# Gate rows by a DRAM detour instead of row products on TensorE (adaLN layer, one core)

## The chip, the cores and the metric

The kernel runs on one core of a Trainium2 chip. The metric is the device time in microseconds. Engines: TensorE (PE, with its weight loads as PEld), VectorE (DVE), ScalarE (ACT), GpSimd (POOL) and SyncE (SP), which issues nearly all transfers here.

## The reference, cut to what matters

```
x: (2, 2048, 512) f32;  c: (2, 512);  wmod: (512, 6*512)
mod = (silu(c) @ wmod).reshape(2, 6, 1, 512)
sa, ca, ga, sb, cb, gb = mod[:, 0..5]
ga = (2*(ga >= 0) - 1) * max(|ga|, 0.25)          # gb the same
h = layernorm(x) * (1 + ca) + sa
Q = relu(rope(h @ W_Q)); H = tanh(Q + hh_b)
n = group_norm(H) * gn_w + gn_b                   # 32 groups of 16 channels in each row
x = x + ga * reshape(transpose(n))                # (T, C) read as (C, T), then reshaped to (T, C)
h = layernorm(x) * (1 + cb) + sb
x = x + gb * ffn(h)                               # silu(h @ lut[gate].T) * (h @ lut[up].T) @ lut[down].T
```

The gates `ga` and `gb` are 512 numbers for each of the two batches. They are wanted in two forms: as columns, one channel to a partition (`vec[:, GA]`, 128 partitions x 4 chunks x 2 batches), and as rows, all 512 channels alike in every partition (`gaB`, `gbB`: 128 x 2 x 512).

## The kernel before, in words

Every engine has its own program, written out by hand; they meet at semaphores. Tokens go in blocks of 512 (`BLK`), four to a batch (`NB`). Ahead of the loop TensorE makes the modulation vectors: `mod_vec(sections)` multiplies 128x128 pieces of `wmod` (f32) with the two columns of `silu(c)`, 16 products of 2 columns for a section, which the profile records as 32 matmuls; `mod_row(s, banks)` multiplies with one column of `silu(c)` broadcast, so that all 128 rows of the result are alike, 8 products of 512 columns for a section (16 records). VectorE's `gate_of` makes the sign and floor of 0.25 out of either, in four operations.

A block `attn_block(q)` of batch 0 is, on TensorE: `project` (48 products with W_Q), two `sum_chunk`, `transpose_x` of the next x block, `sum_chunk`, `sum_chunk`, `transpose_g` of the scaled H. The `sum_chunk` products turn one-hot masks of the FFN's indices (`masks` on VectorE, `half_idx` on ScalarE) into FFN weights; ScalarE takes them out (`summed_out`) into `w_all`, where the pieces of `wmod` lie until they are overwritten. VectorE runs rope, centring, layer norm statistics (`stats`), the group scale (`group_scale`) and the residual (`residual`). ScalarE runs `norm`, `affine`, `tanh`, `square`. GpSimd makes the low halves of the f16 pairs (`split_lo`) and adds the bias rows by an accumulating transfer (`add_bias_rows`). Blocks 0 to 2 of batch 0 are alike, but block NB-2 = 2 has `mod_vec((SB, CB))` between its last two `sum_chunk`, and block 3 (`last`) has `mod_row(GB, QY)` ahead of its `transpose_g`. After that come six more chunks, the layer norms of the first two FFN blocks, and from about 268 us on the FFN of batch 0 with the rest of the weight building, then batch 1 in the same manner without any of the above.

What hangs on the gate rows: `make_bias(b)` on ScalarE multiplies `gaB[:, b]` with the four columns of `gn_b` (four operations), SP stores that (`store_bias`) to `bias_dram`, and GpSimd adds it to the residual rows. `gbB` is first read by `down_out`, at the end of the FFN's first group.

SP's program is one queue of issues in written order, each of which may first wait for a semaphore:

```
load_idx(w = 2, 3)
q = 0: store_bias(0) | load_x(1), load_rows(1) | load_idx(4..7) | store of x2 block 0
q = 1, 2: load_x(q+1), load_rows | load_idx x4 | store of x2 block q
q = 3: load_idx x3 | store_bias(1) | four stores of x2 | wait x2_out, load_x (first FFN block) | load_idx(19) ...
```

Of the kernel before, what the change touches and what calls it, by code (L numbers as in the profile page):

```python
# [28 lines left out]
F32 = mybir.dt.float32  # L29
# [67 lines left out]
def build(nc, x, wq, hh_b, gn_w, gn_b, lut, idx, c_t, wmod, cos, sin, out):  # L97
    x2_dram = nc.dram_tensor("x2_dram", (BATCH, NB, P, A * C), F32, kind="Internal").ap()
    bias_dram = nc.dram_tensor("bias_dram", (BATCH, P, K * C), F32, kind="Internal").ap()
    x_toks = x.rearrange("b (m a p) n -> b m p a n", p=P, a=A)  # L100
# [3 lines left out]
    with ExitStack() as ctx:  # L104
        def sb(name, shape, dt):
            return ctx.enter_context(nc.sbuf_tensor(name, shape, dt))
# [32 lines left out]
        vec = sb("vec", [P, 5, K, BATCH], F32)  # L139
# [61 lines left out]
        silu_c = sem("silu_c"); vec_mm = sem("vec_mm"); row_mm = sem("row_mm")  # L201
        vec_ready = sem("vec_ready"); row_ready = sem("row_ready")
# [31 lines left out]
        def _(sp):  # L234
# [57 lines left out]

            for q in range(NB):
                if q == 0:
                    store_bias(0)
                if q + 1 < NB:
                    load_x(x_toks[0, q + 1], q + 1)
                    reach(sp, x2_out, 16 * q)
                    load_rows((q + 1) % 2, rows_of_block(0, q + 1))
# [3 lines left out]
                if last:  # L303
                    store_bias(1)
# [160 lines left out]
        def _(act):  # L465
# [96 lines left out]
            act.wait_ge(row_ready, 1)  # L562
# [121 lines left out]
        def _(dve):  # L684
# [81 lines left out]
            def group_scale(n, b, masks_par=None):  # L766
# [3 lines left out]
                rsqrt(gs[:, 1], gs[:, 2], gs[:, 3], masks_par)  # L770
                r = gs[:, 3].rearrange("p (a g) -> p a g", a=A)
# [147 lines left out]
            vps = bank(QY[1])[:, 0:5 * K * BATCH].rearrange("p (s k b) -> p s k b", s=5, k=K)  # L919
# [14 lines left out]

            def gates_of_attn():

                dve.wait_ge(vec_mm, 2)
                flat = lambda t: t.rearrange("p k b -> p (k b)")
                step(gate_of(flat(vec[:, GA]), flat(gate_ps[:, GA]), gs[:, 3, 0:K * BATCH],
                             gs[:, 3, K * BATCH:2 * K * BATCH]))  # L940
                for b in range(BATCH):
                    dve.wait_ge(row_mm, b + 1)
                    step(gate_of(gaB[:, b], bank(GU[b]), hd[:, 0], hd[:, 1]))
                    ins = v.memset(col[:, 14:15], 0.0)  # L944
                ins.then_inc(row_ready, 1)
# [5 lines left out]
            def scales_of_ffn():  # L951

                dve.wait_ge(vec_mm, 3)
                v.tensor_copy(vec[:, SB], vps[:, SB])
                v.tensor_scalar(vec[:, CB], vps[:, CB], 1.0, None, ALU.add).then_inc(vec_ready, 1)
# [38 lines left out]
            for b in range(BATCH):  # L994
                dve.wait_ge(row_mm, BATCH + b + 1)
                step(gate_of(gbB[:, b], bank(QY[b]), hd[:, 0], hd[:, 1]))


# [72 lines left out]
        def _(pe):  # L1071
# [106 lines left out]
            def mod_row(s, banks):  # L1178
                if banks is QY:
                    pe.wait_ge(q_taken, A * NB)  # L1180
                pe.wait_ge(mod_in[s], 16)
                for b in range(BATCH):
                    for k in range(K):
                        ins = nc.tensor.matmul(bank(banks[b]), cT[:, k, b:b + 1].broadcast_to((P, P)),
                                               mod_w[s][:, k], start=k == 0, stop=k == K - 1)
                    ins.then_inc(row_mm, 1)

# [5 lines left out]
            mod_row(GA, GU)  # L1193
# [3 lines left out]
            def attn_block(q, last=False, scales=False):  # L1197
# [4 lines left out]
                if last:  # L1202
                    mod_row(GB, QY)
                    transpose_g(q, q)
                else:
                    transpose_x(q + 1, q)
                sum_chunk(w + 2, 0)
                if scales:
                    mod_vec((SB, CB))
# [4 lines left out]
            pe.wait_ge(row_ready, 1)  # L1214
# [112 lines left out]
```

## Time and profile before

| | |
|---|---|
| device time, 3 runs | 1064.23 to 1067.11 us, median 1066.49 |
| the profiled execution | 1066.71 us, span 1064.9 us |
| busy: PE, PEld, DVE, ACT, POOL | 90%, 44%, 56%, 39%, 16% of the span |
| mean granted TensorE clock | 0.958 |
| HBM | 64.50 MB read, 18.87 MB written |

A busy share is an average over stages with different limits: the first 270 us, where the change lies, alternate between the engines, while the later part is nearly all TensorE. In rows of the timeline the first number is the start in us from the span's start, the second the duration; "x16" counts records, and the bracket tells how long the engine was idle before it and who ended that. An SPq row is the issue of a transfer, not its flight.

### The profile page before, as it was taken

Reading aid. Unit: us, or ns where it says so; the run is one execution under the profiler, and the core shown is the slowest. Engines: PE = TensorE matmul, PEld = TensorE weight load, DVE = VectorE, ACT = ScalarE, POOL = GpSimd, SP = SyncE. Lnnn points to the kernel's source line nnn. Section 1 sums busy time; section 2 is a strip of 40 time slices with the busy share of each in tenths; the row PEclk is TensorE's granted clock in tenths of the full one; section 3 lists DMA queues with packets and bytes.
Section 4 is the critical chain, followed back from the end, with each engine's and each line's share of the span. In section 5 each row is a group of like instructions: output and inputs, shape, how many; then the busy total and the mean of one; then the engine's idle time right before and its main releaser. Section 6 shows DMA issues by size and latency. Waiting matters only on the chain.

```text
span 1064.9 us, 13246 instructions
## 1 busy us (share of the span) xinstructions
PE 962.3 (90%) x4480; PEld 467.2 (44%) x4480; DVE 597.5 (56%) x1384; ACT 416.8 (39%) x626; POOL 170.2 (16%) x151
## 2 busy tenths in 40 slices
PE   5869569986888988999998989999999999999998
PEld 5534326434333433444444444444444444444443
DVE  5599995886588873333887876432222432222312
ACT  2365864458565642225543532331222422222200
POOL 3111202003466641112202200110000001000000
PEclk9989887988899999999999999999999999999999
DMA  8668363270101011234135114222000113000011
GB/s 291 218 172 217 74 182 71 68 238 1 38 22 30 20 56 73 79 109 119 34 124 145 35 57 147 81 79 89 0 0 0 51 40 109 0 0 0 1 40 40
DMA packets 33738, 83.91 MB, mean 79 GB/s; under 512 B 2976, under 2 KB 2976, under 8 KB 30368
## 3 DMA queue, kind: packets, MB, share of 16 engines
q1 hardware_dynamic: 32544, 75.00, 21.4%
q0 software_dynamic: 1152, 8.39, 4.2%
q8 instruction: 22, 0.36, 0.1%
q14 instruction: 20, 0.16, 0.0%
HBM read 64.50 MB, written 18.87 MB: 78 GB/s over the span
## 4 chain that ended last, share of the span: by engine, by line
PE 68%; DVE 16%; ACT 7%; issue 6%; DMA 2%; SPq 1%; POOL 1%; ACTq 0%; DVEq 0%
PE ps L1127 27%; PE ps L1161 22%; PE ps L1094 7%; PE ps L1116 4%; PE ps L1082 2%; DVE R L820 2%; PE ps L1139 2%; ACT w_all L532 2%; PE ps L1174 2%; DVE hid L798 1%; DMA w_all<-wmod_dram 1%; DVE hd L829 1%; ACT R L541 1%; PE ps L1106 1%; ACT h L480 1%
## 5 line engine op out<-in xcount | busy, mean ns | idle before, releaser
L1127 PE MATMUL ps<-h,w_all 128*128 128x512 f16 x1920 | 424.8, 383 | 19.1 <-DVE hd L829 16.4
L1127 PEld LDWEIGHTS ps<-h,w_all 128*128 (+1 forms) x1920 | 188.7, 99 | 252.6 <-issue 19.9
L1161 PE MATMUL ps<-w_all,hid 128*128 128x512 f16 x1056 | 231.2, 381 | 4.7 <-DVE w_all L1011 4.7
L1161 PEld LDWEIGHTS ps<-w_all,hid 128*128 128x128 f16 x1056 | 103.6, 98 | 129.6 <-DVE w_all L1011 5.2
L829 DVE SCALAR_TENSOR_TENSOR hd<-ps,col,sg 128x512 f32<-128x512 f32 x80 | 59.9, 749 | 149.3 <-ACT sg L502 149.3
L502 ACT ACTIVATE sg<-ps,col 128x512 f32<-128x512 f32 x80 | 54.6, 683 | 181.8 <-PE ps L1127 181.5
L854 DVE SCALAR_TENSOR_TENSOR hd<-ps,col,gbB 128x512 f32<-128x512 f32 x32 | 24.0, 751 | 148.4 <-PE ps L1161 148.2
L517 ACT ACTIVATE hid<-hd 128x512 f32 (+1 forms) x88 | 55.2, 630 | 113.4 <-DVE hd L829 100.2
L407 POOL TENSOR_TENSOR h<-h,h 128x512 f16<-128x512 f32 x32 | 37.2, 1183 | 389.5 <-ACT h L487 389.5
L1094 PE MATMUL ps<-WQ,work 128*128 128x512 f16 x384 | 89.1, 394 | 4.0 <-DVE col L944 3.1
L1116 PE MATMUL ps<-hid,w_all 128*128 128x512 f16 x352 | 87.8, 412 | 4.6 <-ACT w_all L532 4.6
L470 ACT ACTIVATE xa<-xa,ls 128x512 f32<-128x512 f32 x60 | 44.0, 805 | 109.1 <-DVE ls L727 109.1
L407 POOL TENSOR_TENSOR work<-h,work 128x512 f16<-128x512 f32 x32 | 40.7, 1292 | 228.1 <-ACT work L487 228.1
L847 DVE TENSOR_TENSOR hid<-hd,hid 128x512 f32 (+1 forms) x66 | 45.3, 691 | 50.9 <-ACT hid L517 50.9
L798 DVE TENSOR_SCALAR hid<-hid 128x1024 f16<-128x1024 f16 x176 | 70.6, 464 | 4.3 <-PE ps L1116 2.5
L1082 PE MATMUL ps<-ident,xa 128*128 128x128 f32 x240 | 37.9, 311 | 38.1 <-ACT h L480 27.2
L480 ACT ACTIVATE h<-ps,vec 128x512 f32<-128x512 f32 x64 | 48.3, 776 | 54.7 <-PE ps L1082 37.6
L1094 PEld LDWEIGHTS ps<-WQ,work 128*128 128x128 f16 x384 | 38.5, 101 | 53.0 <-issue 12.4
L532 ACT ACTIVATE w_all<-ps 64x512 f32 (+1 forms) x88 | 52.1, 592 | 23.2 <-PE ps L1116 22.1
L1116 PEld LDWEIGHTS ps<-hid,w_all 128*128 128x128 f16 x352 | 37.3, 106 | 52.4 <-issue 17.9
L1082 PEld LDWEIGHTS ps<-ident,xa 128*128 128x128 f32 x240 | 31.5, 160 | 45.6 <-ACT h L480 30.8
L1174 PE MATMUL ps<-cT,w_all 128*128 128x2 f32 x160 | 30.4, 327 | 10.7 <-DMA w_all<-wmod_dram 10.7
(110 smaller groups left out, 833.8 us busy)
## 6 DMA issues: line engine op xcount, KB each, us to landing
R<-x_dram SPq DMA_DIRECT2D x16, 1024.0 KB, 6.6
xa<-x_dram SPq DMA_DIRECT2D x15, 1024.0 KB, 5.9
hid<-idx_dram SPq DMA_DIRECT2D x44, 256.0 KB, 6.9
R<-bias_dram POOLq DMA_DIRECT2D x8, 1024.0 KB, 8.1
out_dram<-R SPq DMA_DIRECT2D x32, 256.0 KB, 2.2
x_dram<-R SPq DMA_DIRECT2D x7, 1024.0 KB, 5.1
w_all<-wmod_dram SPq DMA_DIRECT2D x6, 1024.0 KB, 15.2
h<-idx_dram SPq DMA_DIRECT2D x11, 256.0 KB, 2.6
```

What stands on the lines that cost most here:

```text
L407: nc.gpsimd.tensor_tensor(lo[:, k], h32[:, k % 2], hi[:, k], ALU.subtract).then_inc(lo_ready, 1)
L480: nc.scalar.activation(h32[:, k % 2], bank(banks[k % len(banks)]), ACT.Identity, bias=vec[:, shift, k, b:b + 1], scale=vec[:, scale, k, b: ...
L502: nc.scalar.activation(sg[:, s], bank(GU[2 * s]), ACT.Silu, scale=c_is).then_inc(silu_ready, 1)
L517: nc.scalar.activation(hid[0][:, bass.ds((j * S + s) * BLK, BLK)], hd[:, s], ACT.Copy) \
L532: ins = nc.scalar.activation(W[h][rows, bass.ds(w * BLK, BLK)], bank(GU[2 * par + half])[h * HALF:(h + 1) * HALF], ACT.Copy)
L798: ins = v.tensor_scalar(onehot[par][:, v_], idx16[par], float(v_), None, ALU.is_equal)
L829: v.scalar_tensor_tensor(hd[:, s], bank(GU[2 * s + 1]), c_kappa, sg[:, s], ALU.mult, ALU.mult) \
L1082: ins = nc.tensor.transpose(bank(banks[k % len(banks)])[:, a * P:(a + 1) * P], x_[:, a, k * P:(k + 1) * P], ident[:])
L1094: ins = nc.tensor.matmul(bank(QY[a % 2]), hq[hp][:, k, a * P:(a + 1) * P], WQ[wp][:, k], start=(k == 0 and i == 0), stop=(k == K - 1 and i ...
L1116: ins = nc.tensor.matmul(bank(GU[2 * par + half]), diag[:, v_], onehot[par][:, v_, half], start=v_ == 0, stop=v_ == V - 1)
L1127: ins = nc.tensor.matmul(bank(GU[2 * s + t]), W[wp][:, bass.ds(at, P)], h2[hp][:, s, k], start=(k == 0 and i == 0), stop=(k == K - 1 and i ...
L1161: ins = nc.tensor.matmul(bank(QY[par]), hid[hp][:, bass.ds(at, P)], W[wp][:, w_at:w_at + BLK], start=(j == 0 and i == 0), stop=(j == J - 1 ...
```

## The change

Both gates are made as columns only. The 8 row products of GA before block 0, the 8 of GB in block 3 and the wide `gate_of` on `gaB` and `gbB` (four operations of 128x512 for each batch) go. GB gets 16 column products in `mod_vec((SB, CB, GB))`, and its `gate_of` runs over 8 columns. The rows come by a detour: SP stores the 128x8 columns element by element to `gate_dram` (8 x 128, transposed on the way), waits for that, and loads each batch's 512 numbers back into all 128 partitions, as 128 x 4 pieces of 512 bytes.

```diff
+    gate_dram = nc.dram_tensor("gate_dram", (2, K * BATCH, P), F32, kind="Internal").ap()
...
+            def store_gates(i, s):
+
+                sp.wait_ge(gates_ready, i + 1)
+                sp.dma_start(gate_dram[i].rearrange("n p -> p n"), vec[:, s].rearrange("p k b -> p (k b)"),
+                             allow_slow_non_contiguous=True).then_inc(gates_out, 16)
+
+            def load_gate_rows(i, tile):
+                sp.wait_ge(gates_out, 16 * (i + 1))
+                for b in range(BATCH):
+                    sp.dma_start(tile[:, b].rearrange("p (k n) -> p k n", k=K),
+                                 gate_dram[i].rearrange("(k b) p -> b k p", b=BATCH)[b].partition_broadcast(P)) \
+                      .then_inc(row_in[i], 16)
+
+            store_gates(0, GA)
+            load_gate_rows(0, gaB)
             for q in range(NB):
                 if q == 0:
                     store_bias(0)
+                if q == NB - 1:
+                    store_gates(1, GB)
...
                 if last:
+                    load_gate_rows(1, gbB)
                     store_bias(1)
...
-            act.wait_ge(row_ready, 1)
+            act.wait_ge(row_in[0], 16 * BATCH)
             make_bias(0)
...
                 rsqrt(gs[:, 1], gs[:, 2], gs[:, 3], masks_par)
+                dve.wait_ge(gates_ready, 1)
...
+            def gate_columns(s, from_ps):
+
+                flat = lambda t: t.rearrange("p k b -> p (k b)")
+                n = K * BATCH
+                gate_of(flat(vec[:, s]), flat(from_ps[:, s]), hd[:, 0, 0:n], hd[:, 0, n:2 * n]).then_inc(gates_ready, 1)
+
             def gates_of_attn():
 
                 dve.wait_ge(vec_mm, 2)
-                flat = lambda t: t.rearrange("p k b -> p (k b)")
-                step(gate_of(flat(vec[:, GA]), flat(gate_ps[:, GA]), gs[:, 3, 0:K * BATCH],
-                             gs[:, 3, K * BATCH:2 * K * BATCH]))
-                for b in range(BATCH):
-                    dve.wait_ge(row_mm, b + 1)
-                    step(gate_of(gaB[:, b], bank(GU[b]), hd[:, 0], hd[:, 1]))
-                    ins = v.memset(col[:, 14:15], 0.0)
-                ins.then_inc(row_ready, 1)
+                gate_columns(GA, gate_ps)
...
                 dve.wait_ge(vec_mm, 3)
+                gate_columns(GB, vps)
...
-            for b in range(BATCH):
-                dve.wait_ge(row_mm, BATCH + b + 1)
-                step(gate_of(gbB[:, b], bank(QY[b]), hd[:, 0], hd[:, 1]))
-
-
+            dve.wait_ge(row_in[1], 16 * BATCH)
             low_bit(SUMMED, SUMMED % 2)
...
             transpose_x(0, 0)
-            mod_row(GA, GU)
...
                 if last:
-                    mod_row(GB, QY)
                     transpose_g(q, q)
...
                 if scales:
-                    mod_vec((SB, CB))
+                    mod_vec((SB, CB, GB))
...
-            pe.wait_ge(row_ready, 1)
+            pe.wait_ge(gates_ready, 1)
```

SP's issues at the start, from the last index loads ahead of block 0 on, before:

```order
L245 DMA hid<-idx_dram 64x2x512 [waits idx16_ready]
L245 DMA hid<-idx_dram 64x2x512
L291 DMA bias_dram<-h_0 128x2048 [waits bias_rows_ready]
L238 DMA xa<-x_dram 128x4x512 [waits xt_ready]
L253 DMA R<-x_dram 128x4x512
```

The same place in the changed kernel (L298 is `store_gates`, L304 `load_gate_rows`, L293 `store_bias`, L240 `load_x`):

```order
L247 DMA hid<-idx_dram 64x2x512 [waits idx16_ready]
L247 DMA hid<-idx_dram 64x2x512
L298 DMA gate_dram<-vec 128x8x1 [waits gates_ready]
L304 DMA gaB<-gate_dram 128x4x128 [waits gates_out]
L304 DMA gaB<-gate_dram 128x4x128
L293 DMA bias_dram<-h_0 128x2048 [waits bias_rows_ready]
L240 DMA xa<-x_dram 128x4x512 [waits xt_ready]
L255 DMA R<-x_dram 128x4x512
```

Three issues, two of them behind waits, now stand ahead of the bias store and of the load of x block 1. SP's issues in block 3, from the store of x2 block 2 on, in the changed kernel (before, the row of `gate_dram<-vec` and the two of `gbB<-gate_dram` aren't there, and the others stand in the same order):

```order
L327 DMA x_dram<-R 128x4x512 [waits x2_ready]
L298 DMA gate_dram<-vec 128x8x1 [waits gates_ready]
L247 DMA hid<-idx_dram 64x2x512 [waits idx16_ready]
L247 DMA hid<-idx_dram 64x2x512
...
L304 DMA gbB<-gate_dram 128x4x128 [waits gates_out]
L304 DMA gbB<-gate_dram 128x4x128
L293 DMA bias_dram<-h_1 128x2048 [waits bias_rows_ready]
L331 DMA x_dram<-R 128x512 [waits x2_ready] x4
L240 DMA xa<-x_dram 128x2048 [waits xt_ready,x2_out]
```

The two loads of `gbB` stand ahead of the bias store, the four x2 stores and the first FFN load. TensorE's products from block 2 to block 3 (L1174 is `mod_vec`, L1184 `mod_row`, L1094 `project`, L1116 `sum_chunk`, L1106 `transpose_g`), before:

```order
L1116 MATMUL ps<-hid,w_all 128x512 x16
L1174 MATMUL ps<-cT,w_all 128x2 x32
L1116 MATMUL ps<-hid,w_all 128x512 x16
L1106 MATMUL ps<-ident,work 128x128 x16
L1094 MATMUL ps<-WQ,work 128x512 x48
L1116 MATMUL ps<-hid,w_all 128x512 x32
L1184 MATMUL ps<-w_all,cT 128x512 x8
L1106 MATMUL ps<-ident,work 128x128 x16
```

and in the changed kernel (L1191, L1111, L1133, L1123 are the same functions):

```order
L1133 MATMUL ps<-hid,w_all 128x512 x16
L1191 MATMUL ps<-cT,w_all 128x2 x48
L1133 MATMUL ps<-hid,w_all 128x512 x16
L1123 MATMUL ps<-ident,work 128x128 x16
L1111 MATMUL ps<-WQ,work 128x512 x48
L1133 MATMUL ps<-hid,w_all 128x512 x32
L1123 MATMUL ps<-ident,work 128x128 x16
```

The 16 column products of GB joined block 2, and the 8 row products of block 3 are gone. In the order a product is one row; the profile shows an f32 product as two records.

## Rows read from the trace of the kernel before

**Rows 1.** The page: shares of the chain that ended last, by engine.

```profile
PE 68%; DVE 16%; ACT 7%; issue 6%; DMA 2%; SPq 1%; POOL 1%; ACTq 0%; DVEq 0%
```

**Rows 2.** The chain in order of time, 0 to 420 us: start, duration, what.

```profile
58.76 2.38 DVE st L718 x4
...
165.72 9.44 PE ps L1174 x64
175.16 6.04 PE ps L1116 x16
...
221.13 0.61 SPq L245
221.79 6.83 DMA hid<-idx_dram
```

**Rows 3.** Timeline of the start: start, duration, engine, line.

```profile
0.74 0.40 SPq L262 DMA_DIRECT2D cT<-c_t_dram  x1
...
32.75 0.17 DVE L928 SCALAR_TENSOR_TENSOR vec<-gs 128x8 f32<-128x8 f32 x1
...
35.09 7.92 PE L1184 MATMUL ps<-w_all,cT 128*128 128x512 f32 x16
...
38.42 2.27 POOL L407 TENSOR_TENSOR work<-h,work 128x512 f16<-128x512 f32 x2 [1.47 <-ACT work L487]
...
45.69 2.56 ACT L552 ACTIVATE h<-gaB,gnb 128x512 f32<-128x512 f32 x4 [6.83 <-DVE col L944]
...
46.11 12.22 PE L1094 MATMUL ps<-WQ,work 128*128 128x512 f16 x48 [3.10 <-DVE col L944]
...
48.67 0.43 SPq L238 DMA_DIRECT2D xa<-x_dram  x1
```

**Rows 4.** Windows: PE, PEld, DVE, ACT, POOL busy, PEclk, DMA share, GB/s.

```profile
28.00:30.00 2.00, 2.00 (x11) 2.00 (x11) 2.00 (x5) 0.00 (x0) 0.00 (x0) 1.00 1.07 390
...
39.00:40.00 1.00, 1.00 (x4) 0.52 (x3) 0.31 (x1) 0.00 (x0) 1.00 (x2) 1.00 1.04 231
...
42.00:43.00 1.00, 1.00 (x3) 0.19 (x1) 0.23 (x2) 0.00 (x0) 0.00 (x0) 1.00 0.00 0
```

**Rows 5.** Transfers by issue: count, KB each, us to landing (`xa` in 14 to 50).

```profile
out_dram<-R SPq DMA_DIRECT2D x32, 256.0 KB, 2.2
...
cT<-c_t_dram SPq DMA_DIRECT2D x1, 4.0 KB, 1.7
...
gnw<-gn_w_dram SPq DMA_DIRECT2D x1, 2.0 KB, 3.4
...
xa<-x_dram SPq DMA_DIRECT2D x1, 1024.0 KB, 7.5
```

**Rows 6.** Packets in the windows 1.6 to 2.0, 2.0 to 3.2, 4.4 to 5.4.

```profile
DMA packets 133, 0.00 MB, mean 10 GB/s; under 512 B 133, under 2 KB 133, under 8 KB 133
...
DMA packets 126, 0.01 MB, mean 6 GB/s; under 512 B 126, under 2 KB 126, under 8 KB 126
...
DMA packets 208, 0.08 MB, mean 84 GB/s; under 512 B 168, under 2 KB 168, under 8 KB 208
```

**Rows 7.** Windows of the column products' own records: PE busy, PEclk, DMA share, GB/s.

```profile
168.00:170.00 2.00, 2.00 (x20) 1.00 1.17 263
170.00:172.00 2.00, 2.00 (x11) 0.50 0.83 164
```

**Rows 8.** Timeline of block 3: row product, transposes, SP's issues.

```profile
200.98 7.03 PE L1184 MATMUL ps<-w_all,cT 128*128 128x512 f32 x16
...
208.26 1.09 PE L1106 MATMUL ps<-ident,work 128*128 128x128 f32 x8 [0.26 <-DVE work L775]
...
213.39 0.59 SPq L291 DMA_DIRECT2D bias_dram<-h  x1
...
220.43 0.33 SPq L238 DMA_DIRECT2D xa<-x_dram  x1
```

**Rows 9.** Timeline at the start of the FFN: VectorE's `low_bit`.

```profile
268.55 0.43 DVE L804 TENSOR_SCALAR sq<-h 128x512 int32<-128x512 int32 x1 [6.32 <-DMA h<-idx_dram]
```

More of the change, by code:

```diff
@@ L138, in build @@
         ident = sb("ident", [P, P], F32)
-        vec = sb("vec", [P, 5, K, BATCH], F32)
+        vec = sb("vec", [P, 6, K, BATCH], F32)
         gnw = sb("gnw", [P, K], F32)
@@ L200, in build @@
         dstep = sem("dstep")
-        silu_c = sem("silu_c"); vec_mm = sem("vec_mm"); row_mm = sem("row_mm")
-        vec_ready = sem("vec_ready"); row_ready = sem("row_ready")
+        silu_c = sem("silu_c"); vec_mm = sem("vec_mm")
+        vec_ready = sem("vec_ready"); gates_ready = sem("gates_ready")
+        gates_out = sem("gates_out"); row_in = [sem("row_in0"), sem("row_in1")]
         wq_max = sem("wq_max"); wq_ready = sem("wq_ready")
@@ L916, in _ @@
                             ALU.subtract).then_inc(wq_ready, 1)
-            vps = bank(QY[1])[:, 0:5 * K * BATCH].rearrange("p (s k b) -> p s k b", s=5, k=K)
+            vps = bank(QY[1])[:, 0:6 * K * BATCH].rearrange("p (s k b) -> p s k b", s=6, k=K)
             gate_ps = bank(GU[3])[:, 0:5 * K * BATCH].rearrange("p (s k b) -> p s k b", s=5, k=K)
@@ L1176, in mod_vec @@
                 ins.then_inc(vec_mm, 1)
[L1178 to L1186, printed above, removed]
             pe.wait_ge(silu_c, 1)
```

## Prediction

> **What bounds the kernel now.** I read the page's chain first: TensorE holds 68% of it, VectorE 16% [rows 1]. The change touches only the first 270 us, so I then read the chain in order of time up to 420 us [rows 2]. The reader is to see that pieces the diff touches, or borders on, are on it: VectorE's statistics of x block 1 at 58.76; the 64 column records of `mod_vec((SB, CB))`, 9.44 us from 165.72; and an index load at 221.13 whose data take 6.83 us. Around each I read the timeline (start, duration, idle time before it and who ended that), and for transfers the DMA windows and the issue list.
>
> Start. TensorE makes the row products of the first gate from 35.09 for 7.92 us, VectorE turns them into gates, and only then TensorE goes on, at 46.11 after 3.10 us of idling; ScalarE starts `make_bias(0)` at 45.69, after 6.83 us of waiting for the same rows [rows 3]. The other input of `project` was ready earlier: GpSimd ended its last low halves at 38.42 + 2.27 = 40.69 [rows 3].
>
> Last block of batch 0. The second row product takes 7.03 us from 200.98, and the transposes behind it waited 0.26 us for VectorE's scaling [rows 8]: the product ends just before VectorE does, so it is hidden.
>
> Start of the FFN. VectorE had idled 6.32 us when `low_bit` started at 268.55, until an index load landed [rows 9]. The two wide `gate_of` for `gbB` ahead of it are hidden.
>
> **The change part by part.**
>
> *Removed at no gain.* The second row product (7.03 us of TensorE) held nothing, since VectorE ends later [rows 8]. The wide `gate_of` for `gbB` ends 6.32 us before `low_bit` starts [rows 9]: nothing. If that cover were gone, each would be worth its own length. VectorE's new wait for `row_in[1]` at that place is met some 40 us after the rows are loaded: nothing.
>
> *Removed at the start: up to 5.4 us.* TensorE now needs only the gate columns, ready at 32.75 + 0.17 [rows 3], so `project` can start at 40.7 instead of 46.11. That gain reaches the block only if ScalarE and the next x block follow, and these hang on the reload.
>
> *Added at the start: the detour.* Call R the time at which both halves of `gaB` have landed; it was 45.7 for the computed rows. ScalarE waits at `make_bias(0)` (2.56 us), and behind that wait in its order are `half_idx(2)` and every tanh of block 0. SP is in line too: `store_bias(0)` needs the bias rows, and the load of x block 1 and the residual rows are queued behind it. The x load was issued at 48.67, 3.0 us after the rows were ready, and landed 7.5 us after issue [rows 3, 5], so x lands at R + 10.5. VectorE took those statistics at 58.76 [rows 2]. So they start at R + 10.5 if that is later than the rest, and the term is R + 10.5 - 58.76, or R - 48.3. ScalarE's own line behind the wait (bias rows, one conversion, the first tanh) is shorter than that, so I let the x load decide. Below, `project` at 40.7 allows a gain of 5.4 us at most.
>
> When is R? The store may be issued at 33.0, but it shares SP's queue with six wmod loads and index loads: the DMA engines are full with them through the window from 39 to 40 and empty only in that from 42 [rows 4]. I take 41.5 for its first packet. It is 128 x 8 elements of 4 bytes that lie 512 bytes apart in DRAM: 1024 packets. The trace has no such packet. The nearest rows are small loads: 133 packets in 0.4 us for `cT`, which has the same 128x8 tile but 32 bytes at a time; 126 in 1.2 us in the stretch of the `lutS` broadcast; 208 in 1.0 us in the stretch of `gnw` and `gnb` [rows 6]. So 1024 packets cost 3.1, 9.8 or 4.9 us. I take the middle row, 4.9: landed at 46.4. The loads start about 1.0 us after that (`cT` was issued at 0.74 [rows 3], its packets are in the window from 1.6 [rows 6], and its landing took 1.7 in all [rows 5]). They are 2 x 128 x 4 pieces of 512 bytes, 1024 packets and 0.5 MB. Below they cost what two issues and a 256 KB transfer take, 0.5 + 2.2 = 2.7 us [rows 5]; above 9.8 us, as the broadcast ran. I take 4.0, between the 3.1 and the 4.9 of the two faster stretches, as these packets are as many but each longer. R = 41.5 + 4.9 + 1.0 + 4.0 = 51.4, and the term is 51.4 - 48.3 = **+3.1 us**. Its ends: 41.0 + 3.1 + 1.0 + 2.7 = 47.8, which is -0.5 (with a store as quick as `cT` altogether, 1.7, R is 46.4 and the term -1.9); and 42.0 + 9.8 + 1.0 + 9.8 = 62.6, +14.3.
>
> The Trainium skill (DMA: Bandwidth & Descriptors, Rules for kernel authors) says that a last dimension that isn't contiguous becomes one descriptor per element; no row here shows a transfer of that kind. Its Specifications section puts line rate at 512 bytes and above and read-modify-write below. By that the reload would move 0.5 MB in about 1.3 us at the 390 GB/s of [rows 4], R would be 48.7 and the start +0.4 us in place of my +3.1, while the store would be no quicker than I have it.
>
> *Added in block NB-2: the columns of GB.* `mod_vec` gets 16 more products, 32 records. TensorE is what everything waits for there, from the conversion sums ahead to the transposes behind [rows 2], so all of it is on the path. Up to 170 a stretch of 2.00 us holds 20 records at granted clock 1.00; from 170 the clock is 0.50 and 2.00 us hold 11 [rows 7]. The new records follow where the clock is already at its lower level (1.2 GHz): 32 x 2.00 / 11 = **+5.8 us**. At the full clock they would take 32 x 2.00 / 20 = 3.2 us, the lower end. `gate_columns(GB)` on VectorE is four 128x8 operations of 0.16 to 0.17 us each [rows 3]; TensorE still has 16 chunk products to do, 6.04 us [rows 2], before VectorE gets its transposes: nothing.
>
> *Added in the last block: the second detour.* The store is issued when block 3 begins, some 25 us ahead of 213.39: hidden. The two loads stand in SP's order ahead of `store_bias(1)` and the four x2 stores. SP issued `store_bias(1)` at 213.39, and at 220.43, when the first x2 store had landed, the load of the first FFN block; the index load behind it, issued at 221.13, is on the chain with its 6.83 us [rows 2, 8]. One ring of transfers holds all of this, so 1024 packets ahead delay it by their own time: **+4.0 us** by the price above, 1.3 us below (0.5 MB at 390 GB/s [rows 4]), 9.8 above. The clock term runs beside it: with the row product gone TensorE idles from 201 to 208.26, its clock may fall earlier, and products of the next chunk then run as slowly as the 16 in 6.04 us of block NB-2 [rows 2]. A microsecond or two of that delays ScalarE while SP is delayed by more, so I add nothing.
>
> *Sum.* 3.1 + 5.8 + 4.0 = 12.9 us on the profiled execution's 1066.71 (span 1064.9 and 1.8 around it), which is 0.2 above the median of 1066.49: 1079.6, and rounded with the median 1079.5. With all terms at their lower ends -0.5 + 3.2 + 1.3 = +4.0 (1070.7; 1069.3 with the quickest store), with all at their upper ends 14.3 + 5.8 + 9.8 = +30 (1096.6).
>
> **Rivals.**
>
> 1. *Small packets are cheap*: both transfers run at their lower bounds and the 32 column records carry most of what is lost. For it: packets of 32 bytes ran at 133 in 0.4 us. Against: every broadcast stretch was slower. Time: -0.5 + 5.8 + 1.3 = +6.6, 1073 (1071 if the clock holds as well). Chance 0.2. For the reload this is also the Trainium skill's rule of 512 bytes (DMA: Bandwidth & Descriptors, Specifications).
>
> 2. *The broadcast is dear*: all 128 partitions read the same 512 bytes, as in the `lutS` stretch. Start 41.5 + 4.9 + 1.0 + 9.8 - 48.3 = 8.9, columns 5.8, last block 9.8: +24.5, 1091. Against it: that stretch may also hold time in which no packet was ready. Chance 0.15.
>
> 3. *Not slower: the store is not held up by the queue.* One mechanism, at 33 to 41 us: if the store passes the wmod loads, R is 33.0 + 1.0 + 3.1 + 1.0 + 2.7 = 40.8. It decides from R below 43.2 on; then `project` at 40.7 sets the pace and the start gives the whole -5.0. With 3.2 to 5.8 for the columns and 1.3 for the last block that ends at -0.5 to +2.1, 1066 to 1069. Against it: the DMA windows are full until 40 [rows 4], and `gnw`, 2 KB behind the 256 KB of `hhS`, took 3.4 us to land where `cT` took 1.7 [rows 5]. Chance 0.1; with 0.04 more I allow for a gain below -3.2 by an effect that I don't see, as the freed TensorE and VectorE time.
>
> 4. *My forecast*, +9 to +18: 1076 to 1085, chance 0.51.
>
> **The numbers.** The likeliest is 1079.5. Reaching to rivals 1 and 2 the range is 1070 to 1092. Faster by over 0.3% (3.2 us, about what a measurement here can tell from no change): 0.04; within: 0.10; slower: 0.86.
>
> **What would show it.** Right: the store's landing near 46, `gaB` near 51, `make_bias(0)` on ScalarE after a wait for a DMA, VectorE's statistics of block 1 at about 62; the 96 column records of block NB-2 taking about 15.3 us with the clock at 0.50 in the last 10; the chunk products behind them, now at 175.16, some 9 us later; `store_bias(1)` to the index load stretched by 4 us. Wrong: `gaB` before 47, or the column records at 0.10 us each, or an index load that lands as soon after SP's `store_bias(1)` as before.

## The result

| | before | changed |
|---|---|---|
| device time, median | 1066.39 us (1064.23 to 1067.11, 4 runs) | 1080.68 us (1079.63 to 1082.40, 4 runs) |
| ratio | | 1.0129, interval 1.0107 to 1.0151 |
| span of the profiled execution | 1064.9 us | 1077.9 us |
| mean granted TensorE clock | 0.958 | 0.949 |

The change costs 14.3 us by the medians and 13.0 us in the two profiled spans. The forecast was 1079.5. The total was nearly met, and in part by luck: of its three terms the first two were too small by 2.7 us together, the third was too large by 2.2, and the clock's echo and what was won back later, neither in the sum, nearly cancel too. The store's part of the first term had another reason than the one given.

### The profile page after: what moved, and what is told of

Its sections match the earlier page's. It is cut to its first block, busy times and chain, and to the rows that moved or that the text cites. A ratio compares the mean times of both kernels' runs of the same rounds, so it can differ in the third digit from the quotient of the medians.

```text
span 1077.9 us, 13243 instructions
## 1 busy us (share of the span) xinstructions
PE 956.7 (89%) x4480; PEld 468.1 (43%) x4480; DVE 586.1 (54%) x1370; ACT 415.9 (39%) x626; POOL 170.8 (16%) x151
## 4 chain that ended last, share of the span: by engine, by line
PE 63%; DVE 16%; issue 7%; ACT 6%; DMA 4%; POOL 1%; SPq 1%; ACTq 0%; DVEq 0%; POOLq 0%
PE ps L1144 26%; PE ps L1178 21%; PE ps L1111 6%; PE ps L1133 3%; DVE R L841 2%; PE ps L1099 2%; PE ps L1156 2%; DVE hid L819 2%; PE ps L1191 1%; DMA gate_dram<-vec 1%; ACT w_all L552 1%; DVE hd L850 1%; DVE work L841 1%; DVE xa L830 1%; ACT h L500 1%
## 5 line engine op out<-in xcount | busy, mean ns | idle before, releaser
L1111 PE MATMUL ps<-WQ,work 128*128 128x512 f16 x384 | 89.8, 396 | 7.3 <-POOL work L427 7.2
L1133 PE MATMUL ps<-hid,w_all 128*128 128x512 f16 x352 | 89.4, 418 | 6.4 <-ACT w_all L552 6.4
L427 POOL TENSOR_TENSOR work<-h,work 128x512 f16<-128x512 f32 x32 | 41.4, 1312 | 226.3 <-ACT work L507 226.3
L1111 PEld LDWEIGHTS ps<-WQ,work 128*128 128x128 f16 x384 | 38.7, 102 | 56.3 <-issue 15.9
L1133 PEld LDWEIGHTS ps<-hid,w_all 128*128 128x128 f16 x352 | 37.6, 107 | 55.5 <-issue 21.9
L1191 PE MATMUL ps<-cT,w_all 128*128 128x2 f32 x192 | 37.0, 330 | 10.4 <-DMA w_all<-wmod_dram 10.4
```

Source lines behind the costliest of these rows:

```text
L427: nc.gpsimd.tensor_tensor(lo[:, k], h32[:, k % 2], hi[:, k], ALU.subtract).then_inc(lo_ready, 1)
L1111: ins = nc.tensor.matmul(bank(QY[a % 2]), hq[hp][:, k, a * P:(a + 1) * P], WQ[wp][:, k], start=(k == 0 and i == 0), stop=(k == K - 1 and i ...
L1133: ins = nc.tensor.matmul(bank(GU[2 * par + half]), diag[:, v_], onehot[par][:, v_, half], start=v_ == 0, stop=v_ == V - 1)
```

## The profile after

The page of the changed kernel first: the shares of the chain by engine, beside [rows 1]. Transfers now hold 4% of it where they held 2%, TensorE 63% where it held 68%.

```profile
PE 63%; DVE 16%; issue 7%; ACT 6%; DMA 4%; POOL 1%; SPq 1%; ACTq 0%; DVEq 0%; POOLq 0%
```

The chain in order of time, beside [rows 2] (start, duration, what):

```profile
32.52 0.18 DVE vec L949
32.71 15.79 DMA gate_dram<-vec
...
48.92 4.30 DMA gaB<-gate_dram
...
56.21 7.46 DMA xa<-x_dram
63.69 2.47 DVE st L738 x4
...
171.66 16.07 PE ps L1191 x96
187.73 6.24 PE ps L1133 x16
...
238.33 10.08 DMA hid<-idx_dram
```

A piece of 15.79 us stands where there was none: the store of 4 KB, from its issue to its landing. Behind it are the reload, then ScalarE's bias rows, SP's x load, and the statistics of x block 1 at 63.69 in place of 58.76. That is +4.9 us (+5.0 in the timeline, where they start at 58.68 before). Further on, the column products take 16.07 us in place of 9.44.

The timeline, beside [rows 3] and [rows 8] (start, duration, engine, line; in brackets the idle time ahead and who ended it):

```profile
41.37 13.02 PE L1111 MATMUL ps<-WQ,work 128*128 128x512 f16 x48 [6.36 <-POOL work L427]
...
53.25 2.56 ACT L572 ACTIVATE h<-gaB,gnb 128x512 f32<-128x512 f32 x4 [13.84 <-DMA gaB<-gate_dram]
...
221.04 1.97 PE L1123 MATMUL ps<-ident,work 128*128 128x128 f32 x8 [7.12 <-DVE work L796]
...
226.14 14.58 PE L1133 MATMUL ps<-hid,w_all 128*128 128x512 f16 x64
...
235.26 0.33 SPq L240 DMA_DIRECT2D xa<-x_dram  x1
...
282.01 0.43 DVE L825 TENSOR_SCALAR sq<-h 128x512 int32<-128x512 int32 x1 [10.97 <-DMA h<-idx_dram]
```

TensorE starts block 0 4.7 us earlier than before (46.11), released by GpSimd and no longer by gate rows. It gains nothing by that, since ScalarE sits 13.84 us in front of `make_bias(0)` with every tanh of block 0 behind it.

The transfers, beside [rows 5] and [rows 6]: packets in the windows 40 to 42, 42.4 to 48.5, 51 to 53.3 and 201 to 202, then the issues with count, KB each and median us to landing.

```profile
DMA packets 952, 0.08 MB, mean 39 GB/s; under 512 B 916, under 2 KB 916, under 8 KB 952
...
DMA packets 0, 0.00 MB, mean 0 GB/s; under 512 B 0, under 2 KB 0, under 8 KB 0
...
DMA packets 866, 0.43 MB, mean 186 GB/s; under 512 B 32, under 2 KB 866, under 8 KB 866
...
DMA packets 1078, 0.12 MB, mean 123 GB/s; under 512 B 1020, under 2 KB 1020, under 8 KB 1078
...
gaB<-gate_dram SPq DMA_DIRECT2D x2, 256.0 KB, 4.1
gbB<-gate_dram SPq DMA_DIRECT2D x2, 256.0 KB, 4.9
gate_dram<-vec SPq DMA_DIRECT2D x2, 4.0 KB, 14.3
```

916 of the first store's 1024 packets ran in the two us from 40 to 42, and nearly all of the second store's in one us, 201 to 202. So the packets are cheap. Yet the first store landed only at 48.5, after 6.1 us in which the trace has no packet at all, and the median of the two is 14.3 us from issue to landing. The reload behind it is quick: most of its 1024 packets of 512 bytes ran in the third window.

The windows of the column products alone, from 174 in steps of 2 us, beside [rows 7] (PE busy, PEld busy, PEclk, DMA share, GB/s):

```profile
174.00:176.00 2.00, 2.00 (x21) 2.00 (x20) 1.00 1.28 227
176.00:178.00 2.00, 2.00 (x13) 2.00 (x12) 0.54 0.77 147
178.00:180.00 2.00, 2.00 (x11) 2.00 (x11) 0.50 1.00 209
```

The granted clock falls from its upper level (2.4 GHz) to its lower one (1.2 GHz) 4.5 us into these products, where it was 4.3 before, and nearly all that is added runs at the lower one.

## The experiments

The first six take the changed kernel as their base; each ratio is to the kernel before, in five rounds.

**One detour at a time.** In the first kernel GA's rows come from TensorE again, in the second GB's.

```diff
# first: GA by mod_row and gate_of as before; GB's columns, store and reload stay
-            store_gates(0, GA)
-            load_gate_rows(0, gaB)
...
+            mod_row(GA, GU)
# second: GB by mod_row and gate_of as before; GA's store and reload stay
-                if q == NB - 1:
-                    store_gates(1, GB)
...
-                    load_gate_rows(1, gbB)
...
+                    mod_row(GB, QY)
...
-                    mod_vec((SB, CB, GB))
+                    mod_vec((SB, CB))
```

> The gate rows of GA are made by row products again, as before; GB keeps the detour (columns in block 2, store, reload). Theory (the losses add up: start about 5.6 us with its echo in blocks 0 to 2, columns of GB 6.6, reload in block 3 about 1.8, some 1 us won back after 245 us): this kernel keeps only the last three, so 1066.4 + 6.6 + 1.8 - 1 = about 1074. Rival (the start's loss is mostly won back later, since block 3 waits for transfers anyway): 1079 to 1081, near the changed kernel. VectorE's statistics of x block 1 stand at 58.7 again under both.

> GA keeps the detour, GB is made by row products in block 3 again. Theory (losses add up): only the start's 5 to 5.9 us are left, 1071.5 to 1072.5. Rival (most of the 14 us is the GB side, the start hides in the later waits): 1067 to 1069. The 64 column records of block 2 take 9.5 to 10 us again.

Measured: GB's side alone 1076.45 us, ratio 1.0089 (1.0074 to 1.0104), GA's side alone 1071.94 us, ratio 1.0057 (1.0038 to 1.0076). Against the 1067.1 of before on that chip these are 9.4 and 4.8 us, together 14.2 of the 14.3. By the ratios they are 0.9% and 0.6%, with intervals of 0.15 and 0.19 points on either side, against 1.3% for both. So within that the losses add up, and neither covers the other. GB's side alone cost more than the 7.4 us that its expectation gave it. The timeline of the first, then of the second:

```profile
165.00 16.50 PE L1195 MATMUL ps<-cT,w_all 128*128 128x2 f32 x96
```

```profile
48.73 0.92 SPq L304 DMA_DIRECT2D gaB<-gate_dram  x2
...
171.39 9.14 PE L1190 MATMUL ps<-cT,w_all 128*128 128x2 f32 x64
...
205.14 7.03 PE L1200 MATMUL ps<-w_all,cT 128*128 128x512 f32 x16
```

With GA's side restored, block NB-2 is reached where it was before (165.0), and the 96 records take 16.5 us where 64 took 9.4 to 9.6: 6.9 us more. Its chunk products of block 3 take 3.9 us more than before up to the next ones (219.63 to 242.56), which is where its profile lost more than expected. With GB's side restored, the column products take about what they took before, but start 5.7 us late.

**The store ahead of the queue.** The three modulation loads that the store stands behind are issued after x block 1 instead.

```diff
-            for s in (SB, CB, GB):
-                load_mod(s)
...
                     load_rows((q + 1) % 2, rows_of_block(0, q + 1))
+                    if q == 0:
+                        for s in (SB, CB, GB):
+                            load_mod(s)
```

> The changed kernel, but SP issues the three wmod loads for SB, CB and GB behind the loads of x block 1 and its rows, so that nothing large stands ahead of the gate store. Theory A (the store waited in line: issued at 32.7, its packets ran at 40 to 43): the packets now run at about 34 to 37; the landing then follows some 6 us behind, near 43, gaB near 48 instead of 53.2, statistics near 58 instead of 63.7, whole kernel 1075 to 1076. Theory B (the landing is late for a reason of its own, such as slow completion of 4-byte writes with nothing ahead): the landing stays near 48 and the time at 1080. Either way the span from last packet to landing tells the second part of the cost.

Measured: 1082.46 us, ratio 1.0141 (1.0120 to 1.0161). Its packets from 34 to 36 and from 34.5 to 44.9, and then its timeline:

```profile
DMA packets 701, 0.00 MB, mean 1 GB/s; under 512 B 701, under 2 KB 701, under 8 KB 701
...
DMA packets 0, 0.00 MB, mean 0 GB/s; under 512 B 0, under 2 KB 0, under 8 KB 0
```

```profile
44.95 0.92 SPq L302 DMA_DIRECT2D gaB<-gate_dram  x2
...
83.09 1.97 PE L1100 MATMUL ps<-ident,xa 128*128 128x128 f32 x8 [12.25 <-ACT h L501]
```

The packets did move from 40 to 34, 6 us earlier, but the landing came only 3.6 us earlier: 10.5 us without a packet now lie between the last of them (34.45) and it (44.95). So the queue in front was part of it, and the larger part is a completion that takes its own time. The 3.6 us were then spent, since index data stood behind 3 MB of modulation weights (the second transposes of block 1 at 83.09, where the changed kernel has 81.42). Both theories held in part, and the expected gain in time was a miss: by the ratios this kernel and the changed one can't be told apart.

**The 4-byte elements taken away.** The store writes each partition's 8 numbers side by side, 128 packets of 32 bytes in place of 1024 of 4. The reload is unchanged and so brings the gate numbers in another order.

```diff
-                sp.dma_start(gate_dram[i].rearrange("n p -> p n"), vec[:, s]...,
-                             allow_slow_non_contiguous=True)
+                sp.dma_start(gate_dram[i].rearrange("n p -> (n p)").rearrange("(p n) -> p n", p=P), vec[:, s]...)
```

> The changed kernel with the store laid out so that each partition writes its 8 numbers as 32 bytes in one piece, 128 packets instead of 1024. The reload is unchanged, so it brings the numbers in another order: the gate rows are not those of the reference, the work is the same. Theory (the store waits some 5 to 9 us after its last packet for the completion of its 4-byte writes): the landing follows its last packet by 2 us at most, so it lands at 42 to 43 instead of 48.5, gaB near 47.5, statistics of x block 1 near 58, whole kernel 1074 to 1075.5. Rival (the long completion is that of any store to DRAM behind the wmod loads): landing at 47 or later, 1079 to 1081.

Measured: 1076.38 us, ratio 1.0104 (1.0073 to 1.0135). Its issue list, then its timeline:

```profile
gate_dram<-vec SPq DMA_DIRECT2D x2, 4.0 KB, 6.8
```

```profile
42.52 0.92 SPq L303 DMA_DIRECT2D gaB<-gate_dram  x2
...
218.72 14.46 PE L1132 MATMUL ps<-hid,w_all 128*128 128x512 f16 x64
```

The same 4 KB by the same queue land in 6.8 us at the median instead of 14.3, the first at 42.5 instead of 48.5. Its last packet ran at 41.9, 0.6 us ahead of the landing, where the changed kernel had 6.1. So behind the same queue the time after the packets belongs to the store of 1024 scattered 4-byte elements. Size, number and spacing in DRAM of the pieces changed together here, so which of them matters is open. The other kernels that keep this store behind this queue bear it out: it landed at 47.4 to 49.8 in all of them. In block 3 the kernel is 7.4 us ahead of the changed one (226.14) and at the first FFN product still 5.6 us (276.67 against 282.26). What of it reached the end is not clear: the medians differ by 4.3 us, but this kernel's runs lie between 1072.08 and 1082.01, the two intervals overlap, and the profiled spans differ by 0.9 only. In the FFN of this profile the mean granted clock was 0.75 from 300 to 310 and 0.69 from 350 to 360 and from 390 to 400, where the changed kernel had 0.83, 0.83 and 0.90 (0.92 against 0.95 over the whole stretch from 268 to 437); at 437 it was only 1.0 us ahead.

**GB's columns and rows later.** The 16 products of GB go to block 3, where the row product was, and store and reload of GB behind the first FFN loads.

```diff
-                    mod_vec((SB, CB, GB))
+                    mod_vec((SB, CB))
...
                 if last:
+                    mod_vec((GB,), QY[0])
...
+            store_gates(1, GB)
+            load_gate_rows(1, gbB)
             sp.wait_ge(lo_ready, K * (LN_B[1] + 1))
```

> The changed kernel, but the 16 column products of GB stand in block 3 where the row product stood, in 7 us in which TensorE idles there, and the store and reload of GB come behind the first FFN loads. Theory: both GB terms go (6.6 and 1.8 us): 1080.7 - 8.4 = about 1072, only the start is left. Rival (the time goes with the chunk products at the low clock, wherever TensorE idles or runs 2-column products; block 3 then gets slower): 1075 or more.

Measured: 1074.41 us, ratio 1.0073 (1.0055 to 1.0090). Its timeline:

```profile
205.98 3.98 PE L1193 MATMUL ps<-cT,w_all 128*128 128x2 f32 x32
...
213.26 1.97 PE L1123 MATMUL ps<-ident,work 128*128 128x128 f32 x8 [3.31 <-DVE work L795]
...
247.33 0.93 SPq L304 DMA_DIRECT2D gbB<-gate_dram  x2
...
246.07 1.15 ACT L543 ACTIVATE hid<-hid,shift 128x1024 f16<-128x1024 int32 x1 [2.98 <-DMA hid<-idx_dram]
```

The 32 records took 3.98 us in TensorE's gap and held nothing up there, since TensorE still idled 3.31 us for VectorE behind them, against 6.6 us in block NB-2. But the median is 2.4 us above what was expected, and the trace shows a loss of that size (by the ratios this kernel can't be told from the one with GB's rows restored). The store was issued at 236.85, right behind two index loads; its packets were over by 242, no packet ran until 247, and it landed at 247.33. ScalarE got its index data, issued *before* the store, only at 246.07, after 2.98 us of idling. In the changed kernel the same is seen at the start: the last report of the index load issued at 29.29, ahead of the store, comes at 46.81, and with the store of 32-byte pieces at 42.33. So the slow completion also holds back the neighbour ahead of it in the queue. The Trainium skill (DMA: Bandwidth & Descriptors, Why a DMA increments its semaphore by 16 and not by 1) says that each DMA engine reports by a write of its own, which lands only after that engine's data. The trace agrees in so far as this store's landing is sixteen reports, from 241.54 to 247.31. Why the reports of an earlier load wait with them, no run here shows.

**Only GB's reload later.**

```diff
                 if last:
-                    load_gate_rows(1, gbB)
...
+            load_gate_rows(1, gbB)
             sp.wait_ge(lo_ready, K * (LN_B[1] + 1))
```

> The changed kernel with only the reload of gbB moved behind the loads of the first two FFN blocks, where SP waits anyway. Theory: what the reload costs at its place in block 3 (SP's two issues and 1024 packets ahead of the x2 stores, 1.8 us up to the index load that ScalarE waits for) is given back: 1078 to 1079.5, and the index load lands 12.9 us later than before instead of 14.6. Rival (block 3 is late only by the lower clock after the removed row product): no change, 1080 to 1081.

Measured: 1078.04 us, ratio 1.0126 (1.0111 to 1.0140). Its timeline, then that of the changed kernel, then a row of the kernel before:

```profile
223.20 15.79 PE L1133 MATMUL ps<-hid,w_all 128*128 128x512 f16 x64
...
242.35 3.61 PE L1133 MATMUL ps<-hid,w_all 128*128 128x512 f16 x16 [3.37 <-ACT w_all L552]
```

```profile
226.18 1.13 SPq L304 DMA_DIRECT2D gbB<-gate_dram  x2
227.35 1.77 SPq L293 DMA_DIRECT2D bias_dram<-h  x1
...
243.38 1.15 ACT L544 ACTIVATE hid<-hid,shift 128x1024 f16<-128x1024 int32 x1 [5.81 <-DMA hid<-idx_dram]
```

```profile
228.73 1.15 ACT L524 ACTIVATE hid<-hid,shift 128x1024 f16<-128x1024 int32 x1 [4.02 <-DMA hid<-idx_dram]
```

From the 64 chunk records to the next 16 it takes 19.15 us here, 20.96 in the changed kernel (226.14 to 247.10), 19.08 before. In the changed kernel SP's two issues alone put 1.1 us ahead of `store_bias(1)`, and from there the index data reach ScalarE 0.7 us later than before (227.35 to 243.38, where it was 213.39 to 228.73). That makes 1.8 us for the reload in SP's order. The size is not firm: this stretch takes 20.96 to 22.93 us in the four profiles with the reload in it, and 19.08 to 20.65 in the others. By the ratios the two kernels can't be told apart.

**GA's detour with nothing behind it.** From here on GB's rows come by products as before, and GA's detour is freed of what waits behind it. SP issues x block 1, its residual rows and the next two pairs of index loads ahead of its wait for the store, and ScalarE makes the bias rows after its second square of block 0.

```diff
-            load_gate_rows(0, gaB)
             for q in range(NB):
-                if q == 0:
-                    store_bias(0)
...
                     load_idx(w, w % 2)
+                    if w == AHEAD + 1:
+                        load_gate_rows(0, gaB)
+                        store_bias(0)
...
-            make_bias(0)
             half_idx(2, 0)
...
+                if bias:
+                    act.wait_ge(row_in[0], 16 * BATCH)
+                    make_bias(0)
                 if not last:
                     norm(q + 1)
```

> GB by row products as before. GA keeps store and reload, but nothing that block 0 needs stands behind them: SP issues the load of x block 1, its rows and two index pairs ahead of the wait for the store, and ScalarE makes the bias rows after the second square of block 0. Theory (the detour cost time only by what was queued behind its waits; TensorE's earlier start was real): project still starts near 41.5 instead of 46, statistics of x block 1 near 54 to 55, whole kernel 1062 to 1063.5, faster than both. Rival (project at the low clock and the slow store take the gain back): 1065 to 1067.

Measured: 1066.32 us, ratio 0.9999 (0.9981 to 1.0017). Its timeline:

```profile
53.32 2.46 DVE L737 BATCH_NORM_STATS2 st<-xa 128x6 f32<-128x512 f32 x4
...
49.94 1.41 SPq L304 DMA_DIRECT2D gaB<-gate_dram  x2
...
62.02 2.56 ACT L569 ACTIVATE h<-gaB,gnb 128x512 f32<-128x512 f32 x4 [7.96 <-DMA gaB<-gate_dram]
```

The whole loss of the start is gone (GA's side alone was at 1.0057), and the statistics of block 1 begin 5.4 us earlier than before the change. The expected gain didn't come: the reload, now behind SP's index loads, is issued at 49.94 and lands at 62.0, and ScalarE waits 7.96 us for it ahead of the norm of block 1, which starts where it did before (64.48 against 63.97).

**The bias rows elsewhere.** In the first of these two kernels GpSimd makes them, in the second ScalarE does, ahead of its second copy of sums.

```diff
# first
...
+            for k in range(K):
+                ins = nc.gpsimd.tensor_scalar(bias_rows[0][:, k * C:(k + 1) * C], gaB[:, 0], gnb[:, k:k + 1], None, ALU.mult)
...
# second
...
                 square(q, 2); square(q, 3)
                 if not last:
                     half_idx(w + 4, 0)
+                if bias:
+                    make_bias(0)
```

> The kernel with GA's detour hidden and GB's row products kept (e7), with the four products of block 0's bias rows moved from ScalarE to GpSimd, which has nothing to do between 40 and 69 us there. Theory A (the 5.4 us by which the statistics of block 1 begin earlier in e7 are real and were only given back where ScalarE waited 7.96 us for gaB ahead of norm(1)): norm(1) at 58.5 to 59.5 instead of 64.48, the second transposes at about 71.5 instead of 76.66, and all behind it 4.5 to 5.5 us earlier, so 1061 to 1062.5 us, ratio about 0.995 to 0.996. Theory B (something else holds norm(1) or the echo behind it: the bias rows reach GpSimd's accumulate too late for the residual, or the index data for the second half come late): the transposes of block 1 come early, but residual(0) waits, and the time stays within 1.5 us of before, 1065 to 1067.

> As e8, but the four products of the bias rows stay on ScalarE and stand behind the table lookup of the fourth index block, ahead of the second copy of sums. Theory A: norm(1) at about 58.7 and the gain is there, but ScalarE is busy without a break from there to the affine of block 1, so the 2.56 us of the products stand in its way: the second transposes at about 74, the whole 2.5 to 3 us earlier than before, 1063.5 to 1064.5 us, ratio about 0.9975. Theory B: as before or slower, 1065 to 1068.

Measured: 1065.41 us, ratio 0.9988 (0.9971 to 1.0004), and 1065.36 us, ratio 0.9997 (0.9981 to 1.0013). Their timelines, in this order:

```profile
62.69 7.51 POOL L452 TENSOR_SCALAR h<-gaB,gnb 128x512 f32<-128x512 f32 x4 [21.18 <-DMA gaB<-gate_dram]
75.26 1.18 POOL L446 DMA_DIRECT2D R<-bias_dram  x1 [5.06 <-DMA bias_dram<-h]
...
86.88 1.77 PE L1125 MATMUL ps<-ident,work 128*128 128x128 f32 x8 [2.35 <-DVE R L805]
```

```profile
74.58 1.97 PE L1100 MATMUL ps<-ident,xa 128*128 128x128 f32 x8 [10.70 <-ACT h L497]
```

Neither is told apart from before. In both the first transposes of block 1 come about 4 us earlier than before (63.19 and 62.78 against 66.96), and at the chunk products behind block 1's projection 0 to 1 us of that is left (100.01 and 98.75 against 99.77). In the first, the bias rows take 7.51 us on GpSimd, and their store and accumulate reach VectorE's residual late: TensorE waits 2.35 us for it where it waited 0.49. In the second, ScalarE has no gap left there. With the store of 4-byte elements and the reload behind index loads, the detour's whole chain (store, reload, bias, bias store, accumulate) has no slack to hide in before the residual of block 0.

**Eight rows of 512 bytes.** TensorE turns the eight gate columns into eight rows (one transpose, 0.27 us, while it idles), VectorE copies them, and the store is contiguous. The reload is issued right behind block 1's residual rows.

```diff
-                sp.dma_start(gate_dram[i].rearrange("n p -> p n"), vec[:, s]..., allow_slow_non_contiguous=True)
+                sp.wait_ge(rows8_in, 1)
+                sp.dma_start(gate_dram[i], hd[0:K * BATCH, 1, 0:P]).then_inc(gates_out, 16)
...
             transpose_x(0, 0)
+            pe.wait_ge(gates_ready, 1)
+            nc.tensor.transpose(bank(GU[2])[0:K * BATCH, 0:P], vec[:, GA].rearrange("p k b -> p (k b)"),
+                                ident[:]).then_inc(rows8, 1)
```

> As e7 (GA's detour with nothing behind it, GB's row products kept), but the eight gate columns are turned on TensorE into eight rows of 128 first (one transpose behind those of block 0, one copy on VectorE), and the store writes 8 rows of 512 bytes in place of 1024 elements of 4 bytes. The reload is issued right behind block 1's residual rows, about 42 us, and the bias products stand where they stood in e7. Theory A (the time of the detour is the slow completion of the 4-byte writes): the store, issued at 35.5, lands within 5 to 8 us, gaB is there by 48, ScalarE's products run from 54 in a stretch in which it waits for norm(1) anyway, the bias rows are stored by 57 and accumulated long before the residual; the gain of 5.4 us at the statistics of block 1 is kept: 1061 to 1063 us, ratio 0.995 to 0.997. Theory B (the queue in front of the store, 3 MB of modulation weights, sets the landing whatever the packets are): landing near 47, gaB past 52, make_bias up to 3 us late at norm(1), 1064 to 1066. Against both: should norm(1) start at 58.5 and the time still be that of before, then the 5.4 us are no gain at all and something behind block 1 holds the kernel.

Measured: 1064.54 us against 1065.42 of before on that chip, ratio 0.9988 (0.9967 to 1.0008). Its timeline, and then its window from 612 to 616 (PE, PEld, DVE, ACT, POOL busy, PEclk, DMA share, GB/s):

```profile
35.54 0.36 SPq L298 DMA_DIRECT2D gate_dram<-hd  x1
...
42.49 0.92 SPq L303 DMA_DIRECT2D gaB<-gate_dram  x2
...
54.48 2.54 ACT L569 ACTIVATE h<-gaB,gnb 128x512 f32<-128x512 f32 x4
...
71.46 1.97 PE L1108 MATMUL ps<-ident,xa 128*128 128x128 f32 x8 [8.27 <-ACT h L497]
```

```profile
612.00:616.00 4.00, 4.00 (x12) 1.42 (x11) 1.76 (x4) 0.63 (x1) 0.00 (x0) 0.60 0.70 261
```

The store lands in 6.9 us, 0.7 us after the last of its eight packets, `make_bias(0)` waits for nothing, and the second transposes of block 1 come at 71.46, 4.95 us earlier than before. That lead is intact at the first FFN product (263.64 against 268.68) and at 606. Then a dip of the granted clock that before doesn't have there (0.60 from 612 to 616, before 1.00) costs 1.7 us: the 48 products of a `project` take 12.21 us in place of 10.52. The profiled spans differ by 3.5 us. The medians differ by 0.9 only, so the 1061 to 1063 us that were expected were missed, and the interval holds 1. What is shown is that the start's 5 us can be had and carry to the middle of the kernel in the profile; that this kernel beats the one before is not shown.

## Why the prediction was right or wrong

- **The start: +3.1 forecast, +5.0 in the trace.** The mechanism held step by step but one: `project` from 40.7 (41.4), ScalarE at `make_bias(0)` behind the reload, x block 1 landing at R + 10.5 (R + 10.4). The step that failed is "I take the middle row, 4.9: landed at 46.4". It priced the store by its packets. These took some 3 us (the cheapest of my three rows), and the landing came at 48.5, 6.1 us after the last of them. R was 53.2 in place of 51.4, all of it the store: the reload took 4.7 us with its issue, where I had 1.0 + 4.0. The rest of what the store cost lay in a time that no packet row shows, and none of my rows was of a transfer of 4-byte elements.
- **An echo of +0.9 that I did not have.** The second transposes of block 1 were 5.0 us late, the columns in block NB-2 5.9, since chunk products behind the late start ran at a lower mean clock (in block 1 9.16 us for 32 records in place of 8.60, at 0.77 in place of 0.82; in block 2 8.57 in place of 8.29).
- **The columns: +5.8 forecast, +6.6 measured.** Right in place and cause, short in size. The step was "2.00 us hold 11": a window counts a record that its border cuts on both sides, so 11 were in truth under 10: the starts of the records lie 0.213 us apart at the lower clock. 32 of them make 6.8 us, and the clock fell 0.2 us later than before.
- **The reload in block 3: +4.0 forecast, +1.8 measured.** The forecast took the loads' packets to delay the ring by their own time. The step that failed is "1024 packets ahead delay it by their own time". The detour cost 1.8 us there, 1.1 of it SP's two issues, and the index data came only 0.7 us later after `store_bias(1)` than before, which is nearly what I had called a sign of being wrong. With the reload moved away that stretch took what it took before, though other profiles without it took up to 20.65 us.
- **The clock behind the gap.** I let it stand at nothing. TensorE now idles 7.12 us ahead of its transposes, at a clock down to 0.50; they take 1.97 us in place of 1.09, and the chunk behind them still starts 12.8 us late as everything ahead: nothing, as said.
- **Won back later: 1.7 us, not forecast.** From 14.65 us late at the index conversion at 243.38 to 13.6 at the first FFN product and 13.0 at the end. No experiment here shows where.
- **The rivals.** Rival 1 (small packets are cheap) was right about packets and wrong about time: a cheap packet is not a quick landing. Rival 3 (the store isn't held by the queue) was tried by moving the queue away, and the store then still took 12.1 us from issue to landing. Rival 2 (the broadcast is dear) is refuted: the two reloads' transfers took 4.1 and 4.9 us at the median. With the three sizes as measured, the forecast's own sum would be 5.0 + 6.6 + 1.8 = 13.4.

The sum of the trace: 5.0 + 0.9 + 6.6 + 0.3 (small shifts between the columns and block 3) + 1.8 - 1.7 = 12.9, of 13.0 in the spans. The medians give 14.3. The other 1.3 is where the two profiled executions lie among theirs: 1079.73 is 0.95 below the changed kernel's median, 1066.71 is 0.3 above that of before.

## What to carry to other kernels

Price a small transfer by its landing, not by its packets: look at the time between the last packet and the semaphore, and turn scattered elements into rows on an idle engine before storing them, as the last experiment did. When a value is fetched by a detour, list what stands behind each wait that it adds on every engine and queue; here moving those things ahead of the waits won back the whole loss of the start. A gain at the start then stops at the next engine that needs the same value, so follow the value to its last reader.

## What the runs showed of the hardware

- A store of 1024 elements of 4 bytes, 512 bytes apart in DRAM, landed 12.1 to 16.8 us after its issue at the start, with 6.1 us of that after its last packet in the changed kernel and 10.5 with the queue moved away. The same 4 KB as 128 pieces of 32 bytes or as 8 rows of 512 bytes, both contiguous in DRAM, landed at 42.5, 0.6 and 0.7 us after the last packet. The Trainium skill (DMA: Bandwidth & Descriptors, Specifications) puts read-modify-write below 512 bytes; by these rows the 32-byte pieces were as quick as the rows of 512, and only the scattered 4-byte ones were slow.
- That completion held back an index load issued ahead of it: ScalarE waited 2.98 us for it, and at the start its last report came at 46.81 in place of 42.33.
- Records of two-column f32 products start 0.11 us apart at the upper clock and 0.213 us at the lower, in both kernels. The granted clock fell while TensorE ran them without a break, 4.3 us after they began before and 4.5 in the changed kernel.
- A kernel that reached the FFN 5.0 us earlier kept 3.5 of it in its span: a dip of the granted clock took 1.7. One that was 5.6 us ahead of the changed kernel was 1.0 ahead at 437 us, with a mean granted clock of 0.92 in place of 0.95 from 268 to 437.
